# Reordered loads, gates and Pool work in a two-stage attention and feed-forward kernel on eight cores

### What does this kernel compute?

```python
q, k = swish(x @ Wq), swish(x @ Wk)          # 4 heads of 256
v = x @ Wv
f = log_sigmoid(x @ Wf) / 8                  # 4 heads x 64 slots
s = 1 - exp(f)
# for each position, with carried states hk [256, 64] and hv [64, 256]:
hk = hk * exp(f) + outer(k, s)
p  = softmax((q / 16) @ hk)
hv = hv * exp(f) + outer(s, v)
o  = p @ hv
o = o * rsqrt(mean(o*o) + 1e-5) * g_norm_w
x = layernorm(x + o @ Wo)
hidden = x @ W1 + b1                         # 1024 -> 4096
act = relu(hidden + c(theta) * sin(theta + 0.1 * hidden))
x = layernorm(x + act @ W2 + b2)             # 4096 -> 1024
```

### Which lines change?

- Start: Wk comes in eight pieces, not four. z(0) stands ahead of the last two query products, and unit 0's values' products behind its logits.
- Pool, in each unit: first Z's square and the next unit's gate, then the key state (hkc, hkb), the scale of the output (the power to -1/2), then the value state (hvb), then the layer norm of the unit before. The next chunk of x is asked for at the end of the second-to-last unit of a chunk, not at the head of the last.
- W1 comes in 16 pieces, in units 26 to 31, not in four in units 26, 28 and 31.
- In units 28 to 30 one values' product changes places with a W1 product; from w1(0, 18) on three PSUM banks are used; out_transpose(31) and out_product(31) stand one and two products later.
- VectorE: in units 1 to 3 the output's normalisation stands behind the logits; W1's first tail of a unit ahead of the logits. ScalarE: the square for the layer norm is last in the unit.
- The last row's statistics are on VectorE, with one power on Pool.

```diff
             return [qk_item(u // 4 + 1, 4 * (u % 4) + i) for i in range(4)]
-        return [("w1", 0, 4 * (u - NU + 4) + i) for i in range(4)]
+        w = [("w1", 0, 4 * (u - NU + 4) + i) for i in range(4)]
+        return w if u + 1 == NU else [w[0], ("v", u + 1, 1), w[1], w[2]]
...
+        if u < NU - 4:
+            return [("z", u + 1), ("v", u + 1, 0), ("v", u + 1, 1)]
         if u + 1 < NU:
-            return [("z", u + 1), ("v", u + 1, 0), ("v", u + 1, 1)]
+            return [("z", u + 1), ("v", u + 1, 0), ("w1", 0, 4 * (u - NU + 4) + 3)]
         return [("w1", 0, 16), ("w1", 0, 17), None]
...
             [qk_item(0, i) for i in range(8, 16)]
-    plan += START + [("z", 0), ("v", 0, 0), ("v", 0, 1)]
+    plan += START[:-2] + [("z", 0)] + START[-2:]
     for u in range(NU):
         f, m = fills(u), mids(u)
-        plan += [it for it in (f[0], m[0], m[1], f[1], f[2], f[3], m[2]) if it is not None]
+        first_v = [("v", 0, 0), ("v", 0, 1)] if u == 0 else []
+        plan += [it for it in [f[0]] + first_v + [m[0], m[1], f[1], f[2], f[3], m[2]] if it is not None]
     for c in range(NC):
...
     idx = {it: n for n, it in enumerate(plan)}
-    first_own = idx[("w1", 1, 0)]
-    bank = [n % 2 if n < first_own else (n - first_own) % 4 for n in range(len(plan))]
-    prev = [max([m for m in range(max(0, n - 12), n) if bank[m] == bank[n]], default=None)
-            for n in range(len(plan))]
+    first3, first4 = idx[("w1", 0, 18)], idx[("w1", 1, 0)]
+    bank = [n % 2 for n in range(first3)]
+    bank += [(bank[-1] ^ 1, bank[-1], 3)[i % 3] for i in range(first4 - first3)]
+    bank += [i % 4 for i in range(len(plan) - first4)]
+    prev = [max([m for m in range(n) if bank[m] == bank[n]], default=None) for n in range(len(plan))]
...
+    w1_pieces = {NU - 6: (0, 1), NU - 5: (2, 3), NU - 4: (4, 5), NU - 3: (6, 7, 8), NU - 2: (9, 10, 11),
+                 NU - 1: (12, 13, 14, 15)}
...
             load_x(0)
-            for nm, dst, src in (("wk", wk, wk_h), ("wq", wq, wq_h)):
-                for i in range(4):
-                    e.dma_start(out=dst[:, 2 * i:2 * i + 2], in_=src.ap()[:, 2 * i:2 * i + 2]
-                                ).then_inc(S["d_%s%d" % (nm, i)], 16)
-                if nm == "wk":
-                    load_x(1)
+            for i in range(8):
+                e.dma_start(out=wk[:, i], in_=wk_h.ap()[:, i]).then_inc(S["d_wk%d" % i], 16)
+            load_x(1)
+            for i in range(4):
+                e.dma_start(out=wq[:, 2 * i:2 * i + 2], in_=wq_h.ap()[:, 2 * i:2 * i + 2]).then_inc(S["d_wq%d" % i], 16)
             e.dma_start(out=wf[:], in_=wf_h.ap()).then_inc(S["d_wf"], 16)
...
+            def load_w1(i):
+                b, f = i // 4, 2 * (i % 4)
+                if i == 0:
+                    e.wait_ge(S["pe_fill"], idx[("k", NC - 1, 7)] + 1)
+                elif i == 4:
+                    e.wait_ge(S["pe_fill"], idx[("q", NC - 1, 7)] + 1)
+                elif i == 8:
+                    e.wait_ge(S["pe_L"], NU - 4)
+                elif i == 12:
+                    e.wait_ge(S["pe_fill"], idx[("v", NU - 1, 1)] + 1)
+                e.dma_start(out=w1[b][:, f:f + 2], in_=w1_h.ap()[:, 2 * i:2 * i + 2]).then_inc(S["d_w1_%d" % b], 16)
...
             for u in range(NU):
-                if u % 4 == 3 and u // 4 + 2 < NC:
-                    e.wait_ge(S["pe_fill"], idx[("v", u, 1)] + 1)
-                    load_x(u // 4 + 2)
-                elif 5 <= u < 26:
+                if 5 <= u < 26 and w2_piece[u] is not None:
                     i = w2_piece[u]
-                    if i is not None:
-                        e.dma_start(out=w2b_h.ap()[:, 2 * i:2 * i + 2, :], in_=w2_h.ap()[:, 2 * i:2 * i + 2, :]
-                                    ).then_inc(S["d_w2c"], 16)
-                if u == NU - 6:
-                    e.wait_ge(S["pe_fill"], idx[("k", NC - 1, 7)] + 1)
-                    e.dma_start(out=w1[0][:], in_=w1_h.ap()[:, 0:8]).then_inc(S["d_w1_0"], 16)
-                if u == NU - 4:
-                    e.wait_ge(S["pe_fill"], idx[("q", NC - 1, 7)] + 1)
-                    e.dma_start(out=w1[1][:], in_=w1_h.ap()[:, 8:16]).then_inc(S["d_w1_1"], 16)
-                    e.wait_ge(S["pe_L"], NU - 4)
-                    e.dma_start(out=w1[2][:], in_=w1_h.ap()[:, 16:24]).then_inc(S["d_w1_2"], 16)
-                if u == NU - 1:
-                    e.wait_ge(S["pe_fill"], idx[("v", NU - 1, 1)] + 1)
-                    e.dma_start(out=w1[3][:], in_=w1_h.ap()[:, 24:32]).then_inc(S["d_w1_3"], 16)
+                    e.dma_start(out=w2b_h.ap()[:, 2 * i:2 * i + 2, :], in_=w2_h.ap()[:, 2 * i:2 * i + 2, :]
+                                ).then_inc(S["d_w2c"], 16)
+                for i in w1_pieces.get(u, ()):
+                    load_w1(i)
+                e.wait_ge(S["dv_Z"], u + 1)
+                e.tensor_tensor(sml[:, 36:40], sml[:, 4:8], sml[:, 4:8], ALU.mult).then_inc(S["po_zz"], 1)
+                e.wait_ge(S["po_zz"], 2 * u + 1)
+                e.tensor_scalar(sml[:, 8:12], sml[:, 36:40], 256.0 * EPS, 0.0, ALU.mult, ALU.add).then_inc(S["po_zz"], 1)
+                if u + 1 < NU:
+                    gate_P(u + 1)
                 if has_update(u):
...
+                e.wait_ge(S["po_zz"], 2 * u + 2)
+                e.wait_ge(S["ac_osq"], 4 * u + 4)
+                e.tensor_tensor(sml[:, 16:20], sml[:, 12:16], sml[:, 8:12], ALU.add).then_inc(S["po_rt"], 1)
+                e.wait_ge(S["po_rt"], u + 1)
+                if u >= 1:
+                    e.wait_ge(S["dv_on"], 4 * u)
+                e.tensor_tensor(sml[:, 20:24], sml[:, 16:20], NHALF.broadcast_to([128, 4]), ALU.pow
+                                ).then_inc(S["po_r"], 1)
+                if u % 4 == 2 and u // 4 + 2 < NC:
+                    e.wait_ge(S["pe_fill"], idx[("v", u + 1, 1)] + 1)
+                    load_x(u // 4 + 2)
+                if has_update(u):
+                    n = updates_before(u)
                     e.wait_ge(S["dv_hv"], n + 1)
...
                                     .broadcast_to([128, 2, 256]), ALU.mult).then_inc(S["po_hvb"], 1)
-                e.wait_ge(S["dv_Z"], u + 1)
-                e.tensor_tensor(sml[:, 36:40], sml[:, 4:8], sml[:, 4:8], ALU.mult).then_inc(S["po_zz"], 1)
-                e.wait_ge(S["po_zz"], 2 * u + 1)
-                e.tensor_scalar(sml[:, 8:12], sml[:, 36:40], 256.0 * EPS, 0.0, ALU.mult, ALU.add).then_inc(S["po_zz"], 1)
-                if u + 1 < NU:
-                    gate_P(u + 1)
                 if u >= 1:
...
-                e.wait_ge(S["po_zz"], 2 * u + 2)
-                e.wait_ge(S["ac_osq"], 4 * u + 4)
-                e.tensor_tensor(sml[:, 16:20], sml[:, 12:16], sml[:, 8:12], ALU.add).then_inc(S["po_rt"], 1)
-                e.wait_ge(S["po_rt"], u + 1)
-                if u >= 1:
-                    e.wait_ge(S["dv_on"], 4 * u)
-                e.tensor_tensor(sml[:, 20:24], sml[:, 16:20], NHALF.broadcast_to([128, 4]), ALU.pow
-                                ).then_inc(S["po_r"], 1)
-                if u >= 1:
                     x1_norm(u - 1)
...
                 n = 5 * g
+                if g == NU - 1:
+                    e.wait_ge(S["dv_yv"], 6)
+                    e.tensor_tensor(sml[:, 49:50], sml[:, 44:45], NHALF, ALU.pow).then_inc(S["po_yr"], 1)
+                    continue
                 e.wait_ge(S["dv_y"], 2 * g + 2)
...
                 e.tensor_tensor(sml[:, 42:43], sml[:, 48:49], sml[:, 48:49], ALU.mult).then_inc(S["po_y"], 1)
-                if g == NU - 1:
-                    e.wait_ge(S["ac_ysq"], g + 2)
-                    e.tensor_tensor(sml[:, 34:35], sml[:, 34:35], sml[:, 35:36], ALU.add).then_inc(S["po_ysum"], 1)
-                    e.wait_ge(S["po_ysum"], 1)
                 e.wait_ge(S["ac_ysq"], g + 1)
...
                     w = wk if kind == "k" else wq
-                    if c == 0 and f % 2 == 0:
-                        e.wait_ge(S["d_w%s%d" % (kind, f // 2)], 16)
+                    if c == 0 and kind == "k":
+                        e.wait_ge(S["d_wk%d" % f], 16)
+                    elif c == 0 and f % 2 == 0:
+                        e.wait_ge(S["d_wq%d" % (f // 2)], 16)
                     if kind == "k" and f == 0:
...
                     if c == 0 and f % 8 == 0:
-                        e.wait_ge(S["d_w1_%d" % (f // 8)], 16)
+                        e.wait_ge(S["d_w1_%d" % (f // 8)], 64)
                     for dc in range(8):
...
-            for it in START:
+            for it in START[:-2]:
                 product(it)
             product(("z", 0))
-            product(("v", 0, 0))
+            for it in START[-2:]:
+                product(it)
             e.wait_ge(S["d_c"], 16)
             gates(0)
-            product(("v", 0, 1))
             e.wait_ge(S["d_id"], 16)
...
                 k.then_inc(S["pe_L"], 1)
+                if u == 0:
+                    product(("v", 0, 0))
+                    product(("v", 0, 1))
...
```

(84 more changed lines are left out.)

### Where does the old version spend its time?

One profiled execution on the slowest core, in us unless ns is written; L12 is line 12 of the kernel. 1 busy time (PEld: TensorE's weight loads), 2 busy tenths in 40 slices (PEclk: granted clock), 3 DMA queues, 4 the chain that ended last, 5 costly groups with the idle time before them and its releaser, 6 DMA issues.

```text
span 1565.2 us, 25699 instructions; the slowest of 8 cores (1557.4 to 1565.2 us)
## 1 busy us (share of the span) xinstructions
PE 1505.6 (96%) x8448; PEld 725.7 (46%) x8448; DVE 702.1 (45%) x1377; ACT 561.4 (36%) x1095; POOL 508.9 (33%) x807
## 2 busy tenths in 40 slices
PE   5988999999999999889999999999999999999997
PEld 2444555555555554434444444444444444444443
DVE  0144444444444445563263363462552543642632
ACT  2544555555555555342042141130230320320410
POOL 2055666665666665442200201201102102002002
PEclk9999999999999999999999999999999999999999
DMA  9934455535454566659103103104003022031001
GB/s 149 156 59 101 101 118 130 115 99 116 102 115 102 115 139 134 123 118 296 65 0 95 41 1 99 37 1 121 14 12 114 11 63 72 1 81 70 25 28 54
DMA packets 75789, 132.82 MB, mean 85 GB/s; under 512 B 45166, under 2 KB 49292, under 8 KB 73228
## 3 DMA queue, kind: packets, MB, share of 16 engines
q1 hardware_dynamic: 65292, 88.72, 20.3%
q0 software_dynamic: 10368, 42.47, 15.5%
HBM read 114.89 MB, written 50.36 MB: 106 GB/s over the span
## 4 chain that ended last, share of the span: by engine, by line
PE 88%; DMA 4%; ACT 2%; issue 2%; DVE 2%; POOL 1%; POOLq 0%; DVEq 0%; ACTq 0%; SPq 0%
PE ps L628 27%; PE ps L465 27%; PE ps L440 13%; PE ps L485 7%; PE ps L456 5%; PE ps L425 2%; PE ps L448 2%; DMA eblr<-ebl_scr 2%; DMA wk_s<-wk 1%; PE ps L618 1%; PE ps L588 1%; DMA ebl_scr<-eb 1%; DMA xc<-xt 1%; PE ps L508 1%; PE ps L470 1%
## 5 line engine op out<-in xcount | busy, mean ns | idle before, releaser
L465 PE MATMUL ps<-x1t,w 128*128 128x512 bf16 x2048 | 448.6, 380 | 6.0 <-DVE uu L670 5.7
L465 PEld LDWEIGHTS ps<-x1t,w 128*128 128x128 bf16 x2048 | 199.1, 98 | 247.7 <-issue 12.7
L842 ACT ACTIVATE sn<-ps,fwork 128x512 bf16<-128x512 f32 x256 | 175.9, 688 | 261.5 <-PE ps L465 253.0
L670 DVE SCALAR_TENSOR_TENSOR uu<-sn,fwork,ps 128x512 bf16<-128x512 bf16 x256 | 191.1, 746 | 128.5 <-ACT sn L842 128.3
L401 POOL TENSOR_TENSOR small<-small 128x1 f32<-128x1 f32 x32 | 6.2, 193 | 663.8 <-DVE yp L784 663.8
L628 PE MATMUL ps<-w,acl 128*128 128x512 bf16 x992 | 219.2, 379 | 0.0
L628 PE MATMUL ps<-w,ach 128*128 128x512 bf16 x992 | 219.2, 379 | 0.0
L934 ACT ACTIVATE junky<-yp 128x1024 bf16<-128x1024 f32 x31 | 32.8, 1058 | 406.2 <-DVE yp L784 393.3
L784 DVE SCALAR_TENSOR_TENSOR yp<-ps,xr 128x512 f32<-128x512 f32 x64 | 41.7, 689 | 257.4 <-PE ps L628 250.9
L628 PEld LDWEIGHTS ps<-w,acl 128*128 128x128 bf16 x992 | 97.1, 98 | 117.0
L628 PEld LDWEIGHTS ps<-w,ach 128*128 128x128 bf16 x992 | 97.1, 98 | 117.0
(11 more groups left out here) (123 smaller groups left out, 1568.8 us busy)
## 6 DMA issues: line engine op xcount, KB each, us to landing
xres<-x SPq DMA_DIRECT2D x32, 512.0 KB, 5.8
x1f_scr<-x1f SPq DMA_DIRECT2D x32, 512.0 KB, 3.1
xr<-x1f_scr SPq DMA_DIRECT2D x32, 512.0 KB, 3.2
y<-yp SPq DMA_DIRECT2D x31, 512.0 KB, 2.6
xc<-xt POOLq DMA_DIRECT2D x8, 1024.0 KB, 12.6
x1b_scr<-x1f POOLq DMA_DIRECT2D x32, 256.0 KB, 7.2
w2b_scr<-w POOLq DMA_DIRECT2D x16, 512.0 KB, 8.9
w<-w POOLq DMA_DIRECT2D x4, 2048.0 KB, 18.5
```

Source lines behind the costliest of these rows:

```text
L465: k = mm(out[:], w1[f // 8][:, f % 8, dc, :], x1t[:, dc, :], start=dc == 0, stop=dc == 7)
L670: v.scalar_tensor_tensor(uu[m % 2][:], sn[m % 2][:], CC[:, f:f + 1], ps[bank[n]][:], ALU.mult, ALU.add).then_inc(S["dv_u"], 1)
L842: act(sn[m % 2][:], src[:], AF.Sin, scale=0.1, bias=BS[:, f:f + 1]).then_inc(S["ac_fill"], 1)
```

### How fast was the old version?

| | |
|---|---|
| median of 3 runs | 1566.03 us (1565.99 to 1570.02) |
| the profiled execution | 1566.77 us; span of its slowest core 1565.2 us, of all cores 1557.4 to 1565.2 us |
| busy: TensorE, VectorE, ScalarE, Pool | 1505.6 us (96%), 702.1, 561.4, 508.9 us |
| the first key product | at 17.15 us, after 17.1 us of waiting for the first piece of Wk |
| chain that ended last | TensorE 88%, DMA 4%, ScalarE 2%, issue 2%, VectorE 2%, Pool 1% |
| TensorE's last product ends | at 1555.5 us |
| last row: statistics on Pool | 1557.18 to 1558.97 us |

### What was expected?

The prediction took TensorE, busy 96% of the span, to bound the kernel. Its terms, 7 + 8 + 4 + 1.5 + 1 = 21.5 us, of which it kept 20, gave 1546 us, between 1537 and 1557 us.

### Faster or slower?

New time over old: 0.9942, so faster.

The changed kernel takes 1557.93 us (median of 4 runs, 1556.75 to 1560.18) beside 1566.53 us; the ratio is 0.9942, with a 95% interval of 0.9923 to 0.9961. The forecast was 1546 us, in a range of 1537 to 1557 us.

What follows compares the result with a forecast made beforehand.

Steps and rivals of the forecast that it cites:

- TensorE bounds the kernel, the change acts only at the edges, and the second stage leaves no gap: Whole kernel: TensorE busy 96% of the span; gains only at the start, first units, end of attention and after last product.
- The first units would gain 7 us: First units, up to 200 us: earlier z(0), logits and x request gain 7 us net, after 1.5 us of new waits.
- The 19.45 us broadcast as the root of the waits at the end, and W1's pieces as the cure: End of attention: broadcast beside W1's 2 MB loads delays Pool, VectorE, TensorE; 512 KB pieces bring it under 10 us.
- 8 us at the end of attention: End of attention, 650 to 727 us: the shorter broadcast was to gain 8 us of TensorE's idle time and lost clock.
- 4 us of clock returned: First units and end of attention: of 10.2 us lost to the granted clock, perhaps 4 return.
- 1.5 us at the start: Start of the kernel: halving Wk's first piece gains 1.5 us.
- 1 us at the end by the last row's statistics: After the last product: the last row's statistics lose Pool steps worth 1 us.
- The strongest rival, Pool falling behind in every unit: All 32 units: Pool's lag costs a third of a microsecond each, no gain anywhere, about 1576 us; chance of slower 0.03.

### Why the forecast had the direction and missed the size

The time fell by 8.6 us, where 20 were forecast, and lay 0.9 us above the upper end of the range. **The main cause of what was gained is two reorderings, ScalarE's inside a unit and the earlier request for the next chunk of x on Pool: from unit 4 to unit 28 the kernel takes 456.9 us and not 465.7. The main cause of what was missed is that three other parts of the change each cost 3 to 5 us.** With W1 loaded in four loads as before the kernel took 1554.0 us and not 1557.9; with that and the old end of attention 1549.0 us; with the first unit alone as before 1554.4 us. A kernel with all three put back was not run.

- **TensorE bounds the kernel, the change acts only at the edges, and the second stage leaves no gap: wrong in two places.** The middle of attention was not without gaps. At each chunk's first unit TensorE waited 0.57 us for the last queries' eviction, behind four squares on ScalarE. Units 8 to 28 fell from 384.2 to 380.6 us, and with ScalarE's old order alone they took 384.3 us and the kernel 1563.1 us. The sum had no term for this, so 3.6 us of the gain are luck. And the second stage, put at nothing, takes 833.9 us and not 829.0.
- **The first units would gain 7 us: a failed step, half came.** From the first product to unit 8 the kernel takes 194.0 us and not 197.6. Units 4 to 8 gained: 76.3 us in place of 81.5, since the chunk of x that cost 2.0 to 4.1 us was asked for in time, and 1.2 us of it came by ScalarE's order. The early request does this with either order of Pool's states: with the states first again and the request early, these units took 76.7 us. The reverse does not hold. With the new order and the request back at the head of the unit they took 83.1 to 83.6 us, and the kernel 1.4% more than before, since the new order reaches that point, measured against TensorE, 2.2 us later in the first chunk and 3.4 to 3.7 us later in the others. But the reordered first unit lost. From the first product to unit 4 the kernel took 117.7 us and not 116.1, and 114.6 us with the first unit as before. The new waits of 0.75, 0.47 and 0.60 us were forecast as 1.5 us, which is close. The clock that went with them was not in the sum: the granted clock from 86 to 98 us was 0.86 with them and 1.00 without, on the same core. It is not the waits alone, as three of the eight cores kept a clock of 1.00 with the same waits.
- **The 19.45 us broadcast as the root of the waits at the end, and W1's pieces as the cure: the step that failed most.** The pieces did shorten the broadcast, to 3 to 8 us. But with W1 whole it took 19.4 us again and the kernel was 4.0 us faster. What made the broadcast costly was Pool's order, which held the next unit's gate behind the state that waits for it. With the gate first Pool lost 2.9 us in place of 13. With the states first again, everything else equal, TensorE waited up to 4.7 us for the gate's product and the kernel went from 1554.0 to 1558.5 us. Beside the new order the pieces cured what was already cured, and their price was new waits for W1: 1.5 to 3.4 us at its first product, because half of its first quarter is now asked for a unit later. Whether pieces would have helped with the old order was not run.
- **8 us at the end of attention: 5.0 came, and they were given back.** From unit 28 to W2's first product the time fell from 123.4 to 118.4 us, and then W2's stage took 4.9 us more. TensorE reached W2 14.3 us earlier than before, but the last quarter of W2 was asked for only 9.5 us earlier and landed only 4.8 us earlier. TensorE needs it 10.5 us behind W2's first product; it landed 4.8 us behind that product before and 14.1 us behind it now. A wait of 1.4 to 3.7 us shows it, and behind it the clock of 724 to 760 us is 0.95 to 0.98 on five of the eight cores (1.00 on all before). Asking for W2's first half sooner did not help. It emptied this wait and opened one of 5.3 to 8.6 us for W1, and the kernel took 1563.4 us. The two transfers share one supply, and it was full (share 0.99). The new places at the end are what made this a loss: with the old ones the last quarter is asked for 14.8 us ahead of W2's first product and not 10.3, the stage is 829.0 us, and the kernel, W1 whole in both, 5.0 us faster. There the end of attention takes 115.8 us, 7.6 less than before, so the 8 us could be had, without the parts of the change that were meant to bring them.
- **4 us of clock returned: mis-sized.** The granted clock of 100 to 200 us rose from 0.97 to 1.00 and that of 650 to 690 us from 0.91 to 1.00 on the slowest cores, but 0.86 at 88 to 100 us stayed and 0.95 came new at 724 to 760 us. The mean of the slowest cores went from 0.992 only to 0.994. The Trainium skill, page "TensorE: Matmul & The Clock Gate", section "What's actually happening", says that the throttled state is the default and activity releases it. The two traces at 86 to 98 us agree: 0.86 with the waits of the first unit, 1.00 without.
- **1.5 us at the start: 0.5 came,** the first product at 16.5 us (median) and not 17.0. TensorE then overtook the second chunk of x and waited 0.7 to 1.4 us for it.
- **1 us at the end by the last row's statistics: the mechanism right, the size off.** From the last product to the scale for the last row 3.0 us pass in place of 3.5. Yet the span behind the last product is 10.5 us and not 9.7. It is 9.5 us in all three runs with W1 whole, so the extra 1.0 us goes with the pieces. It lies behind the landing of the last store, which comes 6.4 to 6.6 us behind the last product either way; why is open.
- **The strongest rival, Pool falling behind in every unit, did not come true.** Units 8 to 28 take 19.0 us each, 0.2 less than before. It shows only where x was asked for at the old place.

### What carries over to other kernels?

An in-order engine that waits for a transfer should do first what others need and what doesn't depend on that transfer; this reordering made a 19 us transfer nearly harmless, where splitting the competing load beside it cost 4 us. Whoever makes the compute ahead of a stage shorter must ask when that stage's weights arrive and which late work frees the room for them: here a load of about 31 us had to be begun some 21 us ahead of the stage's first product to cost nothing. Parts of a change that go in together are worth one run each with a single part put back: here three of them, if their costs add up, cost more (12.6 us) than the whole change gained.

### What was not expected of the hardware?

- Streams of weights near the end of attention filled the DMA engines, before and after: share 1.01 and 333 GB/s from 712 to 726 us in the kernel before, 1.00 and 328 GB/s in the changed one. The Trainium skill, page "HBM Reference", section "Specifications (TRN2)", gives about 358 GB/s effective per core; the window of the changed kernel is 8% below it.
- Waits of 0.4 to 1.1 us, a few microseconds apart, went with a clock of 0.86 for 12 us on five of eight cores: 15 output products took 5.00 us there, where 16 took 3.61 us on a core that had the same waits and kept a clock of 1.00.
- The span behind TensorE's last product was the same on all eight cores of a kernel to 0.1 us (9.7 before, 10.5 with W1 in pieces, 9.5 whole).
